# Both mixtures of experts of a two-layer decoder: gate and up projections eight blocks ahead of routing and down projection

**Trace summary.** One profiled execution on the slowest core, in us unless ns is written; L12 is line 12 of the kernel. 1 busy time (PEld: TensorE's weight loads), 2 busy tenths in 40 slices (PEclk: granted clock), 3 DMA queues, 4 the chain that ended last, 5 costly groups with the idle time before them and its releaser, 6 DMA issues. The chain is left out here.

```text
span 2803.0 us, 33231 instructions
## 1 busy us (share of the span) xinstructions
PE 2456.8 (88%) x12934; PEld 1591.3 (57%) x12934; DVE 1055.9 (38%) x1558; ACT 1997.9 (71%) x1864; POOL 104.2 (4%) x91
## 2 busy tenths in 40 slices
PE   4748888888888693499999999999999999999979
PEld 3632222222222282278777777887777777778768
DVE  5850000000000255544454454444544544444454
ACT  1529999999999612477678677676786777768731
POOL 0500000000000001000000000000000000000020
PEclk8859999999999896599999999999999999999979
DMA  2100000000000102000000000000000000000020
GB/s 32 37 3 1 1 1 1 1 1 1 1 1 1 52 1 57 2 1 1 4 1 1 5 1 1 4 1 5 0 1 5 1 1 4 1 2 1 1 64 8
DMA packets 37512, 21.56 MB, mean 8 GB/s; under 512 B 14128, under 2 KB 34352, under 8 KB 37232
## 3 DMA queue, kind: packets, MB, share of 16 engines
q1 hardware_dynamic: 37360, 19.31, 2.8%
HBM read 18.78 MB, written 0.52 MB: 7 GB/s over the span
## 5 line engine op out<-in xcount | busy, mean ns | idle before, releaser
L1817 DVE TENSOR_TENSOR hed_exps_low<-hed_exps,hed_exps_high 128x1024 fp32r<-128x1024 f32 x472 | 578.4, 1225 | 764.0 <-ACT hed_exps_high L1635 763.7
L767 ACT ACTIVATE loop_exps<-ps 128x1536 f32<-128x1536 f32 x544 | 733.4, 1711 | 26.6 <-PE ps L693 26.5
L1630 ACT ACTIVATE hed_exps<-ps,hed_minus 128x1024 f32<-128x1024 f32 x472 | 527.5, 1118 | 203.1 <-PE ps L1498 202.9
L1635 ACT ACTIVATE hed_exps_high<-ps,hed_minus 128x1024 fp32r<-128x1024 f32 x472 | 527.9, 1118 | 117.3 <-PE ps L1511 116.9
L702 PE MATMUL ps<-loop_exps,ctx_values 128*9 128x512 f32 x3264 | 428.4, 597 | 0.3 <-ACT loop_exps L767 0.3
L1511 PE MATMUL ps<-hed_exps_low,lat_z_rows_high 128*128 128x512 f32 x944 | 375.1, 397 | 1.1 <-issue 1.0
L1498 PE MATMUL ps<-hed_r_media_high,lat_z_cols_high 128*128 128x512 f32 x816 | 339.2, 416 | 39.9 <-ACT hed_exps_high L1635 25.3
L1511 PE MATMUL ps<-hed_exps_high,lat_z_rows_low 128*128 128x512 f32 x944 | 373.2, 395 | 0.0
L693 PEld LDWEIGHTS ps<-loop_query_rows,ctx_key_rows 32*128 32x128 f32 x1632 | 102.8, 182 | 476.4 <-ACT loop_exps L767 460.2
L1511 PE MATMUL ps<-hed_exps_high,lat_z_rows_high 128*128 128x512 f32 x944 | 370.8, 393 | 1.1 <-DVE hed_exps_low L1817 1.1
L693 PE MATMUL ps<-loop_query_rows,ctx_key_rows 32*128 32x512 f32 x1632 | 274.9, 498 | 81.9 <-ACT loop_exps L767 79.8
(11 more groups left out here) (349 smaller groups left out, 2004.5 us busy)
## 6 DMA issues: line engine op xcount, KB each, us to landing
ctxb_rows<-in_ctx SPq DMA_DIRECT2D x16, 192.0 KB, 2.4
mixb_picks_in<-in_picks SPq DMA_DIRECT2D x1, 1024.0 KB, 5.9
mixb_picks_in<-in_picks SPq DMA_DIRECT2D x1, 704.0 KB, 4.0
mixb_w_gate<-in_L_ffn_exp_gate SPq DMA_DIRECT2D x1, 704.0 KB, 5.8
mixb_w_up<-in_L_ffn_exp_up SPq DMA_DIRECT2D x1, 704.0 KB, 7.3
mix_w_down<-in_L_ffn_exp_down SPq DMA_DIRECT2D x1, 704.0 KB, 7.0
x<-in_x SPq DMA_DIRECT2D x1, 512.0 KB, 4.1
lat_w_q<-in_L_xattn_Wq SPq DMA_DIRECT2D x8, 64.0 KB, 1.9
```

What stands on the lines that cost most here:

```text
L767: nc.scalar.activation(exps[:, u % RING, :, :], ps[:, WIDE * (u % 2):WIDE * (u % 2) + WIDE, :], ACT.Exp).then_inc(s_exp, 1)
L1630: nc.scalar.activation(exps[t % 2][:, :], pair, ACT.Exp, bias=minus[:, 0:1]).then_inc(s_exp, 1)
L1635: nc.scalar.activation(high[t % 2][:, :], pair, ACT.Exp, bias=minus[:, 0:1]).then_inc(s_high, 1)
L1817: nc.vector.tensor_tensor(low[t % 2][:, :], exps[t % 2][:, :], high[t % 2][:, :].bitcast(F32), ALU.subtract).then_inc(s_low, 1)
```

**Timings so far.**

| what | value |
|---|---|
| median of 3 runs | 2809.77 us |
| time of the profiled execution | 2804.85 us |
| its span | 2803.0 us |
| mixture 0, first VectorE instruction | 960.88 us |
| mixture 1, first VectorE instruction | 2680.14 us |
| mixture 1, end of the last down product | 2797.45 us |
| granted clock 982 to 990 us, 990 to 1056 us | 0.50, 0.99 |
| granted clock 2694 to 2708 us, 2716 to 2797 us | 0.63, 1.00 |
| TensorE busy 990 to 1056 us, 2716 to 2797 us | 64.61 of 66 us, 81.00 of 81 us |

**Reference program.**

```python
def _swiglu(x, wg, wu, wd):                    # layer 0: every expert and shared unit
    return jax.nn.silu(x @ wg) * (x @ wu) @ wd
def _mlp(x, wg, wu, wd):                       # layer 1: weights stored the other way round
    return jnp.einsum('...i,hi->...h', jax.nn.silu(jnp.einsum('...h,ih->...i', x, wg)) * jnp.einsum('...h,ih->...i', x, wu), wd)
# out[t] = sum over experts of weight[t, e] * ffn_e(xn[t]), and the shared units with weight 1
```

**Change tried.** Gate and up projections of block i run while routing is still computed; the spread and the down product of routed block i - 8 follow behind them (LAG = 8, ten `hidden` buffers). Shared blocks come first and need no routing weight. Weights are split in chunks of four blocks (`chunks`), high on ScalarE between the silus, low on VectorE; GpSimd has no work left. VectorE's first four products stand inside the routing chain. The weights of layer 1 are laid out transposed before the launch, so that mixture 1 has no transposes of weights and no copies of them. The clearing of the down banks moves behind block 1, the memset of `packed` behind the norm, and the last addition and output are done in halves.

```diff
-def route_top2(nc, dve, step, s_vec, s_exp_in, s_exp_out, m, logits, order, weights):
+def route_top2(nc, dve, step, s_vec, s_exp_in, s_exp_out, m, logits, order, weights, product, low_part):
...
-    select(nc, step, s_vec, prob, order, larger, equal, rank, 2)
+    compare(nc, step, s_vec, prob, order, larger, equal)
+    product(0)
+    rank_of(nc, step, s_vec, order, larger, equal, rank, 2)
+    product(1)
...
+    product(2)
...
+    product(3)
+    low_part(2)
...
+    LAG = 8
+    CHUNK = 4
+    NB = LAG + 2
+    order_of = list(range(ROUTED, NH)) + list(range(ROUTED))
...
+    chunks = [(ROUTED * P, width)] + [(lo * P, min(lo + CHUNK, ROUTED) * P) for lo in range(0, ROUTED, CHUNK)]
...
+                def project(i, g):
+                    n, k = order_of[i], rows_of[i]
+                    for c in range(2):
+                        for m, (wp, xp) in enumerate(((w_high, xn_high), (w_low, xn_high), (w_high, xn_low))):
+                            last = nc.tensor.matmul(ps[0:k, 2 * g + c, :], wp[:, g, n * P:n * P + k], xp[:, c * HALF:(c + 1) * HALF],
+                                                    start=m == 0, stop=m == 2)
+                    return last
+                def gate(i):
+                    pe.wait_ge(s_w_low, chunk_of(i) + 1)
+                    if i:
+                        pe.wait_ge(s_silu, i)
+                    project(i, 0).then_inc(s_gate, 1)
+                def up(i):
+                    if i:
+                        pe.wait_ge(s_prod, i)
+                    project(i, 1).then_inc(s_up, 1)
+                def route(i):
+                    n = order_of[i]
+                    if i > SHARED:
+                        pe.wait_ge(s_hidden, i - SHARED)
...
+                for i in range(NH):
+                    gate(i)
+                    if i == LAG:
                         pe.wait_ge(s_packed, 1)
                         for t in range(NT):
-                            last = nc.tensor.transpose(mid[:, t * P:(t + 1) * P], packed[:, t, :].bitcast(F32), ident[:, :])
+                            last = nc.tensor.transpose(turned[:, t * P:(t + 1) * P], packed[:, t, :].bitcast(F32), ident[:, :])
                         last.then_inc(s_routes, 1)
+                        pe.wait_ge(s_picks_kept, 1)
                         pe.wait_ge(s_kept, 1)
+                    if i >= LAG + SHARED:
+                        route(i - LAG)
+                    up(i)
+                    if i == 1:
...
+                    if 1 <= i <= SHARED:
+                        down(i - 1)
+                    if i > LAG + SHARED:
+                        down(i - LAG - 1)
+                for i in range(NH - LAG, NH):
+                    route(i)
+                    down(i - 1)
+                down(NH - 1)
...
+                high_part(1)
+                act.wait_ge(s_picks, 16)
+                nc.scalar.activation(picks[:, :, :], picks_in[:, :, :], ACT.Copy).then_inc(s_picks_kept, 1)
+                prob = scratch["prob"]
+                act.wait_ge(s_exp_in, 1)
...
+                    nc.scalar.activation(silu[i % 2][0:k, :], bank[0:k, 0:T], ACT.Silu).then_inc(s_silu, 1)
+                    if i < NC - 2:
+                        high_part(i + 2)
...
+                def low_part(n):
+                    lo, hi = chunks[n]
+                    dve.wait_ge(s_w_high, n + 1)
+                    nc.vector.tensor_tensor(w_low[:, :, lo:hi], w_in[:, :, lo:hi], w_high[:, :, lo:hi].bitcast(F32), ALU.subtract).then_inc(s_w_low, 1)
+                def product(i):
+                    k = rows_of[i]
+                    dve.wait_ge(s_silu, i + 1)
+                    dve.wait_ge(s_up, i + 1)
+                    if i >= NB:
+                        dve.wait_ge(s_down, i - NB + 1)
+                    nc.vector.tensor_tensor(hidden[i % NB][0:k, :], silu[i % 2][0:k, :], bank[0:k, T:2 * T], ALU.mult).then_inc(s_prod, 1)
+                def weigh(i):
+                    dve.wait_ge(s_prod, i + 1)
+                    dve.wait_ge(s_route, i - SHARED + 1)
+                    nc.vector.tensor_tensor(hidden[i % NB][:, :], hidden[i % NB][:, :], turned, ALU.mult).then_inc(s_hidden, 1)
...
+                for i in range(4, LAG):
+                    product(i)
+                    if i - 1 < NC:
+                        low_part(i - 1)
+                dve.wait_ge(s_routes, 1)
+                step(nc.vector.tensor_copy(route_rows[:, :], turned), s_kept)
+                for i in range(LAG, NH):
+                    if i >= LAG + SHARED:
+                        weigh(i - LAG)
+                    product(i)
+                for i in range(NH - LAG, NH):
+                    weigh(i)
```

More of the change, by code:

```diff
@@ L853, in route_top2, with compare @@
     step(nc.vector.reciprocal(total[:, :], total[:, :]), s_vec)
+    product(2)
     step(nc.vector.tensor_tensor(weights[:, :, :], weights[:, :, :], total[:, :].unsqueeze(2).to_broadcast([P, NT, E]), ALU.mult), s_vec)
-def select(nc, step, s_vec, values, order, larger, equal, rank, top):
+    product(3)
+    low_part(2)
+def compare(nc, step, s_vec, values, order, larger, equal):
     E = order.shape[1]
@@ L864, in select, with rank_of @@
         step(nc.vector.tensor_tensor(equal[:, t, :, :], other, mine, ALU.is_equal), s_vec, wait=t == NT - 1)
+def rank_of(nc, step, s_vec, order, larger, equal, rank, top):
+    E = order.shape[1]
     step(nc.vector.tensor_tensor(equal[:, :, :, :].rearrange("p t e f -> p t (e f)"), equal[:, :, :, :].rearrange("p t e f -> p t (e f)"),
@@ L889, in mixture, with chunk_of @@
+    def chunk_of(i):
+        return 0 if i < SHARED else 1 + order_of[i] // CHUNK
     with ExitStack() as stack:
[L890 to L936, removed]
-                    else:
[L938 to L976, removed]
-                    for n, ((high, low), source) in enumerate(split):
-                        pool.wait_ge(s_high, n + 1)
-                        nc.gpsimd.tensor_tensor(low, source, high.bitcast(F32), ALU.subtract).then_inc(s_low, 1)
-                @block.tensor
-                def _(pe):
-                    pe.wait_ge(s_load, n_loads * 16)
-                    if layer:
-                        nc.tensor.transpose(ps[:, 3, 0:E], router_raw[:, :], ident[0:E, 0:E]).then_inc(s_w_turned, 1)
-                    pe.wait_ge(s_norm, NT)
-                    transpose_tiles(nc, pe, bank, normed, ident, s_turned)
-                    pe.wait_ge(s_xn_a, 1)
-                    pe.wait_ge(s_xn_v, 1)
-                    if layer:
-                        pe.wait_ge(s_router, 1)
-                    for t in range(NT):
-                        last = nc.tensor.matmul(ps[:, 2, t * E:(t + 1) * E], xn[:, t * P:(t + 1) * P], router[:, :], start=True, stop=True)
-                    last.then_inc(s_logit, 1)
-                    if layer:
-                        for n in range(3 * NH):
-                            if n % NH == 0:
-                                pe.wait_ge(s_raw[n // NH], 2 * 16)
-                            if n >= 4:
-                                pe.wait_ge(s_w_kept, n - 3)
-                            nc.tensor.transpose(ps[:, 4 + n % 4, 0:P], raw[:, n // NH, n % NH, :], ident[:, :]).then_inc(s_w_turned, 1)
-                    def turn_routes():
@@ new lines, in mixture @@
+        b = Memory(nc, stack, f"mix{layer}")
+        w_in = b.sb("w_in", [P, 2, NH * P])
+        w_high, w_low = (b.sb(f"w_{part}", [P, 2, NH * P], F32R) for part in ("high", "low"))
+        xn, xn_high, xn_low = b.sb("xn", [P, T]), b.sb("xn_high", [P, T], F32R), b.sb("xn_low", [P, T], F32R)
+        w_down = b.sb("w_down", [P, NH, P])
+        picks_in, picks = b.sb("picks_in", [P, ROUTED, P]), b.sb("picks", [P, ROUTED, P], F32R)
+        route_rows = b.sb("route_rows", [P, T], F32R)
+        R = 4 if layer else 8
@@ new lines, in mixture @@
+        router, order = b.sb("router", [P, E]), b.sb("order", [P, R, R])
+        router_bias = b.sb("router_bias", [P, E]) if layer else None
+        stats, moments, normed = b.sb("stats", [P, NT, 6]), b.sb("moments", [P, NT, 2]), b.sb("normed", [P, NT, P])
+        packed = b.sb("packed", [P, NT, P], F32R)
+        weights = b.sb("weights", [P, NT, E])
+        scratch = {n: b.sb(n, s) for n, s in {"peak": [P, NT], "total": [P, NT], "prob": [P, NT, E], "larger": [P, NT, R, R],
+                                              "equal": [P, NT, R, R], "rank": [P, NT, R], "choice": [P, NT, E], "best": [P, NT, 4, 8],
+                                              "top": [P, NT, 8], "left": [P, NT, E], "groups": [P, NT, 4]}.items()}
@@ new lines, in mixture @@
+        silu = [b.sb(f"silu{n}", [P, T]) for n in range(2)]
+        hidden = [b.sb(f"hidden{n}", [P, T]) for n in range(NB)]
+        zero = b.sb("zero", [P, 1])
+        s_in, s_w_down = [b.sem(f"w_in_loaded{n}") for n in range(2)], b.sem("w_down_loaded")
```

(192 more changed lines are left out.)

113 lines of the change are left out of this document (4 added, 109 removed).

**Estimate beforehand.** It took TensorE to bound a mixture's running blocks, with only the start shortened: gains of some 9 us (second mixture) and 4 us (first), so 2809.8 - 13 = 2797 us, range 2787 to 2804 in 8 of 10 cases.

**Outcome.** Change in run time: -0.38%.

| | before | after |
|---|---|---|
| median | 2809.39 us (5 runs, 2805.54 to 2810.83) | 2795.86 us (5 runs, 2793.77 to 2801.67) |
| ratio, 95% interval | | 0.9962 (0.9949 to 0.9976) |
| time of the profiled execution, span | 2804.85, 2803.0 us | 2795.86, 2794.0 us |

The medians are 13.5 us apart; the ratio is 10.7 us of 2809.4, with an interval from 6.7 to 14.3.

What follows compares the result with a forecast made beforehand.

Steps and rivals of the forecast that it cites:

- 25 us of lead: Start of both mixtures: first gate product about 17 us earlier in the second, 8 us in the first.
- 12 us that come back: Both mixtures: TensorE standing or running slowly, about 8 us in the second and 4 us in the first.
- The steady work stays.: TensorE in both mixtures' blocks: work left as it is, so the steady period of 5.0 us stays.
- a block of the tail: End of a mixture: spreading and down 2.25 us a block against 1.22 us of weighing, so TensorE still bounds it.
- The lead.: First gate product starts earlier, by 8 us in the first mixture and about 17 us in the second.
- GpSimd's splits beside VectorE, 7 us of routing in each mixture.: VectorE's routing: without GpSimd's subtractions beside it, about 7 us shorter in each mixture; one multiply had taken 5.02 us.
- What comes back in the second mixture.: TensorE in the second mixture: about 8 us of standing or slow running, leaving a gain of some 9 us.
- What comes back in the first mixture.: TensorE in the first mixture: about 4 us of standing or slow running, leaving a gain of some 4 us.
- The eight early blocks at half the clock throughout.: TensorE's early blocks: 44 us more against 25 us of lead, ending at about 2828 us; slower had chance 0.04.

**Why the prediction was right, and where its sum was not.**

The kernel became faster, 2809.39 to 2795.86 us, because TensorE now does gate and up products while VectorE still computes routing. With TensorE held until routing was done, and the layout, the splits in chunks and the lag kept, the mixtures took 101.0 and 127.0 us instead of 93.1 and 115.3 (102.5 and 122.9 before the change) and the kernel 2819.05 us. The overlap is worth 7.9 + 11.7 us; what else the change does gains 1.5 us in the first mixture and loses 4.1 us in the second.

The forecast was 2797 us, from 25 us of lead less 12 us that come back. The total was right, in part by luck; its terms stand as follows.

- **The steady work stays.** Right. A block takes 5.01 us on TensorE before and after, a block of the tail 2.24 us where 2.25 was said.
- **The lead.** Right. The first gate product starts 11.6 us after the stage's first VectorE instruction in both mixtures, 20.9 and 29.5 us before the change: a lead of 9.4 and 17.9 us, where 8 and 17 were said.
- **GpSimd's splits beside VectorE, 7 us of routing in each mixture.** Right: the multiply of 256 columns takes 0.42 instead of 5.02 us, two operations of 512 columns 0.7 instead of 4.3 us each. In the kernel without the overlap, where no block's product stands in between, routing ended 7.9 us sooner after the stage's start in the first mixture and took 6.8 us less from the sigmoid on in the second (12.1 instead of 18.9). The Trainium skill, "SBUF — State Buffer", section "SBUF: two separate sides", says that a VectorE operation with two SBUF inputs and a GpSimd operation that reads SBUF take a shared pair of ports in turn: the one that starts first has it for the whole instruction, and the other waits. The traces agree, in the latent attention too, where the same subtraction takes 1.23 us when it starts ahead of GpSimd's addition and 2.93 us when it starts 0.55 us behind it.
- **What comes back in the second mixture.** Forecast 8 us, measured 10.6: the last down product ends 110.0 instead of 117.3 us after the first VectorE instruction, a gain of 7.3 of the 17.9. 3.3 us of it are TensorE standing ahead of the second gate, behind the sigmoid, the copy of picks and its transfer. With that copy moved behind the second silu this standing was gone and the stage 3.5 to 5.7 us shorter. That the copy delays routing was seen; its size was not. No run took the rest apart; in the trace it shows as the first block and half of the second at half the clock, the clearing of the banks, now behind the first gate (1.7 us), 1.4 us of waiting for `route_rows`, and blocks of 3.0 instead of 2.77 us while up waits for the product before it.
- **What comes back in the first mixture.** Forecast 4 us, measured 0.5 (gain 8.85 of 9.4 us). This term was mis-sized: the lead was counted to the first gate only, though the kernel before lost time behind its first gate too. It stood there for GpSimd's low parts of up and for the routing weights until 992.4 us: 10.6 us, 7.8 of them busy at a mean granted clock of 0.57, for one block and eight transposes that take 2.77 + 0.9 us at the full clock. The two windows, before and then after, from the first gate on (us, busy time of PE, PEld, DVE, ACT, POOL, granted clock, DMA):

```profile
981.80:992.40 10.60, 7.80 (x20) 5.19 (x20) 8.13 (x12) 1.02 (x1) 4.19 (x1) 0.57 0.00 0
```

```profile
973.40:984.00 10.60, 10.58 (x36) 7.62 (x37) 8.49 (x30) 6.85 (x8) 0.00 (x0) 0.78 0.10 24
```

- **The eight early blocks at half the clock throughout.** This rival did not happen: the granted clock was 0.78 over those first 10.6 us and 1.00 from 984 us on; in the second mixture 0.90 from 2699 to 2713 us.
- **What no sentence had.** The mixtures gave 16.9 us, not 13, and the stages between them, which the diff does not touch, took 7.1 us more in the profiled execution (1626.5 against 1619.4). With only the second mixture changed they took 1619.6 us, with only the first 1626.2, and then the whole kernel gained nothing (ratio 1.0013). The cause is where TensorE's loop of the latent attention lies in its program: the new first mixture has 14 TensorE instructions more. The old kernel with 13 instructions of met waits added there became 11.5 us slower, with 1630.2 us in these stages; the new one with 13 fewer had 1622.6 us in them and took 2790.9 us. So the forecast is right by two misses that cancel, and that they cancel is luck.

How 13 instructions cost that much is seen only in part. TensorE stops twice at the top of a head instead of once, the second time in the middle of a run of six matmuls without a wait; ScalarE's exponentials come later, and VectorE's subtraction then meets GpSimd's addition and holds TensorE. From GpSimd's first addition in the latent attention to the second mixture, 8.05 us longer after the change, TensorE stood 2.8 us more and was busy 5.3 us more (1268.8 against 1263.5) with as many matmuls: behind the stops the clock is at its lower level for longer. In the third head the granted clock was 0.57 over the 4.0 us behind the one stop before the change, and 0.61 and 0.54 over the two times 4.0 us behind the first of the two stops after it. The Trainium skill, "Runtime: NRT & Kernel Launch", section "Instruction fetch mechanics", says that instructions are fetched in sequence in blocks of 256, and that a taken branch to a block not at hand stalls until it is fetched. The traces agree. The stops lie behind the loop's jump back, and in every pass of the loop that shows them, in all eight kernels, the first ended 1.7 to 1.9 us after a packet of 16384 bytes had landed on the instruction queue (q8), the second 1.2 to 1.5 us after the next such packet. The place of the second moves with the count: it stands ahead of TensorE's 21st record behind the jump (matmuls themselves not counted) in the kernel before, the 20th with one instruction more, the 14th with 13 more, the 13th with 14 more. Why the earlier place costs more was not tried.

**What to carry to other kernels.**

Work that does not need a slow chain's result belongs under that chain, and its gain is counted over the whole stretch in which the engine waited before, not to its first instruction alone. Ahead of the chain on each in-order engine look for what does not belong there: a copy that waited for a 1 MB transfer cost 3.5 to 5.7 us. And when a change alters the number of instructions ahead of a hot loop, compare the stages that it does not touch: here they took back 7 of the 16.9 us gained.

**What was not expected of the hardware.**

Thirteen instructions of one engine, all of them waits that were already met, moved a kernel of 2806 us by 11.5 us (ratio 1.0043, 1.0028 to 1.0057). Over all eight kernels the stages with the loop took 1619.4 to 1622.6 us with the old count of TensorE instructions ahead of it or one more, and 1626.2 to 1630.8 us with 13 or 14 more.
